# Expert stage of an attention and mixture-of-experts kernel: five rounds of 15 tiles, loop or written out

## What was changed

All five rounds are written out on every engine, with constants in the waits. The two extra columns of the table, which held the expert numbers of the last two tiles of the round before, go, as those registers are carried over in the written-out code. The increments of the semaphore `passed` (one for each GELU, one for each tile's scatter), which nothing waits for, go too.

```diff
-        tileE = sb("tileE", [1, NT // W, W + 2], I32)
-        tileR = sb("tileR", [1, NT // W, W + 2], I32)
+        tileE = sb("tileE", [1, NT // W, W], I32)
+        tileR = sb("tileR", [1, NT // W, W], I32)
...
-        def alone(eng):
...
-            eng.sem_inc(passed, 1)
...
                     for table_, a in ((tileE, 0), (tileR, P)):
-                        nc.vector.tensor_copy(table_[:, :, 0:W], p_tile[:, a:a + NT].rearrange(
+                        nc.vector.tensor_copy(table_[:, :, :], p_tile[:, a:a + NT].rearrange(
                             "p (r k) -> p r k", k=W)).then_inc(tab_done, 1)
-                        for b in range(2):
-                            nc.vector.tensor_copy(table_[:, 1:NT // W, W + b],
-                                                  p_tile[:, a + W - 1 - b:a + NT - 1 - b:W]).then_inc(tab_done, 1)
-                    nc.vector.memset(tileE[:, 0, W:W + 2], 0).then_inc(tab_done, 1)
...
             def entry(i, c):
-                at = table[0:1, i, c:c + 1] if isinstance(i, int) else \
-                    table[0:1, bass.ds(i, 1), c:c + 1].rearrange("p r k -> p (r k)")
                 return nc.values_load_multi_w_load_instructions(
-                    at, engines=[kind], min_val=low, max_val=high,
+                    table[0:1, i, c:c + 1], engines=[kind], min_val=low, max_val=high,
...
-            def round_of(i, first, last):
-                which = {}
+            which = {}
+            for i in range(NT // W):
                 if kind == PE:
-                    which = {-1: entry(i, W), -2: entry(i, W + 1)}
+                    which = {c - W: which[c] for c in which if c >= W - 2}
                 for c in range(W):
                     which[c] = entry(i, c)
-                    body(i, c, which, first, last)
-            round_of(0, True, False)
-            round_of(1, False, False)
-            with eng.Fori(2, NT // W - 1) as i:
-                round_of(i, False, False)
-            round_of(NT // W - 1, False, True)
+                    body(i, c, which, i == 0, i == NT // W - 1)
...
-                        alone(act)
...
-                    alone(pool)
...
-                with pool.Fori(1, NT // W) as i:
+                for i in range(1, NT // W):
                     for c in range(W):
                         body(i, c, False, False)
```

More of the change, by code:

```diff
@@ L183, in xattn_ffn_kernel @@
         p_ty = p_y
-        passed = sem("passed")
         wu_in = sem("wu_in")
@@ L1265, in _, with tiles @@
                         down(n, 1)
-        def tiles(eng, kind, table, low, high, body):
+        def tiles(kind, table, low, high, body):
             def entry(i, c):
-                at = table[0:1, i, c:c + 1] if isinstance(i, int) else \
-                    table[0:1, bass.ds(i, 1), c:c + 1].rearrange("p r k -> p (r k)")
                 return nc.values_load_multi_w_load_instructions(
-                    at, engines=[kind], min_val=low, max_val=high,
+                    table[0:1, i, c:c + 1], engines=[kind], min_val=low, max_val=high,
                     skip_runtime_bounds_check_because="the table is made of numbers in this range")[1][0]
-            def round_of(i, first, last):
-                which = {}
+            which = {}
+            for i in range(NT // W):
                 if kind == PE:
-                    which = {-1: entry(i, W), -2: entry(i, W + 1)}
+                    which = {c - W: which[c] for c in which if c >= W - 2}
                 for c in range(W):
                     which[c] = entry(i, c)
-                    body(i, c, which, first, last)
-            round_of(0, True, False)
-            round_of(1, False, False)
-            with eng.Fori(2, NT // W - 1) as i:
-                round_of(i, False, False)
-            round_of(NT // W - 1, False, True)
+                    body(i, c, which, i == 0, i == NT // W - 1)
         assert NT % W == 0
@@ L1303, in body @@
                         "(h p) r -> p h r", p=P)).then_inc(tm_in[c], 16)
-                tiles(sp, mybir.EngineType.SP, tileR, 0, PADROW, body)
+                tiles(mybir.EngineType.SP, tileR, 0, PADROW, body)
             @block.tensor
@@ L1325, in down @@
                     pe.wait_ge(tlo_done, t + 1)
-                    if not (isinstance(i, int) and t == 0):
+                    if not (t == 0):
                         pe.wait_ge(ty_done, t)
@@ L1351, in body @@
                         down(i, c, e)
-                tiles(pe, PE, tileE, 0, E - 1, body)
+                tiles(PE, tileE, 0, E - 1, body)
             @block.scalar
@@ L1359, in high @@
                     act.wait_ge(thid_done, KR * t + KR)
-                    if not (isinstance(i, int) and t < R):
+                    if not (t < R):
                         act.wait_ge(typ_done, t - R + 1)
@@ L1379, in body @@
                         high(i, c)
-                tiles(act, mybir.EngineType.Activation, tileE, 0, E - 1, body)
+                tiles(mybir.EngineType.Activation, tileE, 0, E - 1, body)
             @block.vector
@@ L1423, in body @@
                         outy(i, c, first)
-                tiles(dve, mybir.EngineType.DVE, tileE, 0, E - 1, body)
+                tiles(mybir.EngineType.DVE, tileE, 0, E - 1, body)
             @block.gpsimd
```

## The computation

```python
x = x + birwkv(layernorm(x), ctx, ctx, w, u)          # 8192 tokens, 128 channels
xf = layernorm(x).reshape(-1, 128)
ys = geglu(xf @ Ws1 + bs1) @ Ws2 + bs2                # shared expert
logits = (xf @ Wr + br) / 1.5
top_val, top_idx = top_k(logits, 2)                   # 2 of 12 experts for each token
w = weights(softmax(top_val), top_idx)
h = einsum('nd,edh->enh', xf, We1) + be1[:, None, :]  # 12 experts, 2 * 384 columns
yE = einsum('enh,ehd->end', geglu(h), We2) + be2[:, None, :]
yr = einsum('end,ne->nd', yE, w)
x = x + (ys + yr)
```

## Baseline

| | us |
|---|---|
| median time of 3 runs | 610.48 |
| time of the profiled execution | 611.79 |
| its span | 610.0 |
| TensorE matmul busy | 440.9 (72%) |
| TensorE weight load busy | 355.6 (58%) |
| VectorE busy | 424.4 (70%) |
| ScalarE busy | 317.1 (52%) |
| GpSimd busy | 327.7 (54%) |

### Its profile

How to read it: one execution, slowest core, us unless ns; L and a number is a source line. 1 busy time by engine, 2 the same in 40 slices (tenths; PEclk the granted TensorE clock), 3 DMA queues, 4 the chain that set the end, 5 groups by cost and what they waited for, 6 DMA issues and landing times. The chain is left out here.

```text
span 610.0 us, 16193 instructions
## 1 busy us (share of the span) xinstructions
PE 440.9 (72%) x4814; PEld 355.6 (58%) x4815; DVE 424.4 (70%) x1106; ACT 317.1 (52%) x572; POOL 327.7 (54%) x322
## 2 busy tenths in 40 slices
PE   5688406566445778995599999999998999998000
PEld 2277305465324445663489889978876888996000
DVE  3779986577775666755378888877756777886092
ACT  3473557645256676641266666756654656664000
POOL 4522303777774777762026676666763666676100
PEclk9897757558669789997789999999998999999555
DMA  8940200222120554246244454534432333210299
GB/s 224 257 106 2 88 27 27 84 89 80 59 87 27 165 157 126 86 125 176 47 67 90 97 93 90 92 86 80 70 72 55 74 80 70 55 42 14 108 420 298
DMA packets 115706, 62.38 MB, mean 102 GB/s; under 512 B 67635, under 2 KB 108817, under 8 KB 114608
## 3 DMA queue, kind: packets, MB, share of 16 engines
q1 hardware_dynamic: 106736, 44.51, 29.7%
q0 software_dynamic: 8896, 16.94, 9.2%
HBM read 24.54 MB, written 24.28 MB: 80 GB/s over the span
## 5 line engine op out<-in xcount | busy, mean ns | idle before, releaser
L1432 POOL DMA_INDIRECT expert_out<-dens,ct x150 | 167.3, 1115 | 119.5 <-issue 73.9
L467 POOL DMA_INDIRECT sorted_rows<-rows,slot x128 | 129.5, 1011 | 71.8 <-issue 49.9
L1374 ACT ACTIVATE xn<-p_nd,vcol 128x256 f32<-128x256 f32 x150 | 69.9, 467 | 65.4 <-PE p_nd L1321 62.8
L1413 DVE SCALAR_TENSOR_TENSOR ex<-p_ga,vup,xn 128x256 f32<-128x256 f32 x150 | 72.1, 481 | 33.3 <-ACT xn L1374 20.8
L1337 PE MATMUL p_cy<-region,rows 128*128 x450 | 90.1, 223 | 0.0
L1338 PE MATMUL p_cy<-region,rows 128*128 x450 | 89.2, 220 | 0.0
L1336 PE MATMUL p_cy<-region,rows 128*128 x450 | 87.5, 222 | 1.9 <-DVE dens L1392 1.9
L1402 DVE SCALAR_TENSOR_TENSOR rows<-ex,rows 128x768 f16<-128x768 f32 x75 | 71.9, 958 | 14.9 <-ACT rows L1363 9.5
L1363 ACT ACTIVATE rows<-ex 128x768 f16<-128x768 f32 x75 | 63.1, 842 | 5.3 <-DVE ex L1413 3.2
L1121 PE MATMUL p_xT<-identh,rows 128*128 128x128 f16 x128 | 15.1, 291 | 55.2 <-DVE rows L817 50.4
L1374 ACT ACTIVATE xn<-p_cy,vcol 128x256 f32<-128x256 f32 x75 | 35.6, 475 | 35.8 <-PE p_cy L1321 33.6
(11 more groups left out here) (239 smaller groups left out, 1164.3 us busy)
## 6 DMA issues: line engine op xcount, KB each, us to landing
region<-expert_out SPq DMA_DIRECT2D x8, 1024.0 KB, 12.3
wst<-in_L_ffn_We_dram SPq DMA_DIRECT2D x12, 384.0 KB, 3.7
ct<-in_ctx_dram SPq DMA_DIRECT2D x8, 512.0 KB, 6.5
acc<-in_x_dram SPq DMA_DIRECT2D x8, 512.0 KB, 7.4
rows<-rows SPq DMA_DIRECT2D x8, 512.0 KB, 3.8
out_dram<-acc SPq DMA_DIRECT2D x8, 512.0 KB, 6.1
expert_out<-dens,ct POOLq DMA_INDIRECT x150
wst<-in_L_ffn_We_dram SPq DMA_DIRECT2D x12, 192.0 KB, 4.2
```

The source lines that it names most:

```text
L467: pool.indirect_dma_start(out=sorted_d, out_offset=bass.IndirectOffsetOnAxis(ap=slot[:, k, j, m:m + 1], axis=0), in_=rows[:, k, j, m, :], ...
L1374: nc.scalar.activation(tgl[:, k, :], p_tg[k][:, 0:S], ACT.Gelu, scale=DOWN, bias=vcol[:, bass.ds(e * (2 * KR) + KR + k, 1)]).then_inc(tgl_ ...
L1413: nc.vector.scalar_tensor_tensor(thid[:, c % R, k, :], p_ta[k][:, 0:S], vup[:, bass.ds(e * (2 * KR) + k, 1)], tgl[:, k, :], ALU.add, ALU.m ...
L1432: pool.indirect_dma_start(out=y_d, out_offset=bass.IndirectOffsetOnAxis(ap=tmeta[:, c, h, 1:2].bitcast(U32), axis=0), in_=tyo[:, c % R, h, ...
```

## On the chip

Change in run time: -3.1%.

The kernel after takes 591.81 us (median of 4 runs, 590.91 to 592.62), the kernel before beside it 610.61 us: a ratio of 0.9691, 95% interval 0.9674 to 0.9708. It is 18.8 us faster, and the prediction's range (596.5 to 604.0 us) lies above it.

The account below looks back on a forecast made before the run. TensorE was taken to bound the expert stage. Savings of 5.9 + 5.0 + 1.6 = 12.5 us at most, less 1.5 us for stops in straight code, gave 610.5 - 11 = 599.5 us, range 596.5 to 604.0.

Parts of the forecast that it names:

- TensorE bounds the stage at full clock, and loop tiles are slow because of register arithmetic and computed waits: Expert stage: TensorE busy 29.45 of 30 us in round 1; loop tiles 3.41 and 3.33 us against 3.20.
- the hole: Between the two loop rounds, 440 to 470 us: 272 matmuls, 66 fewer than its neighbours' mean, put at 5.9 us.
- Loop tiles will cost what a tile of round 1 did: Rounds 2 and 3: written out, about 28 undisturbed tiles each save 0.17 us, 5 us in all.
- The back branch, entry and exit of the loop: Loop of rounds 2 and 3: written out, losses go: 5.9 us at back branch, 1.0 at entry, 0.6 at exit.
- Straight code will have small stops of its own: Written-out rounds: long straight code may have small stops, so 1.5 us is taken off the gain.
- The table operations and the unused increments: Five small VectorE operations on the tables, and marks on ScalarE and GpSimd: a few tenths at best.
- The strongest way to the other side: Rival: the 5.7 us stop is code fetching, stays, and two more appear: 617 us; slower overall given 0.04.

Follow-up runs that it names:

- loop on four engines: Kernel before with GpSimd's loop written out and unused increments dropped on ScalarE and GpSimd; other four engines keep the loop of rounds 2 and 3: 606.62 us.

## Review

### Why the prediction had the direction right and the sum too small

The change made the kernel 18.8 us faster (610.6 to 591.8 us), where 11 us were forecast. The runs form a ladder between the two kernels, one part at a time, by their medians:

| from | to | us saved |
|---|---|---|
| before, 610.4 | GpSimd's loop written out, unused increments gone, 606.6 | 3.8 |
| that | branches of the other four engines' loop gone, 603.0 | 3.6 |
| that | computed waits and computed table addresses replaced by constants, 593.7 | 9.3 |
| that | two extra columns and their reads gone (kernel after), 591.8 | 1.9 |

The kernels were timed in three groups, and the kernel before took 610.6, 610.4 and 609.8 us in them, so a step can be off by about 1 us (an estimate from these three).

The main cause is the third step, the register values behind the waits and table reads of the loop's two rounds, worth 9.3 us. Rounds 2 and 3 took 52.7 and 52.0 us with register values and 47.8 and 47.6 us with constants, without a branch in either. Put back singly into the kernel after, the computed waits cost 7.0 us and the computed table addresses 4.9 us; together they cost 9.3. That they overlap is not shown: the growth of rounds 2 and 3 in the profiles is 5.4 and 3.6 us singly and 9.2 us together, which adds up. TensorE bounds the stage, and its stream of instructions is one of those that get longer: it started 337 matmuls in 30 us of round 2 with both and 366 with neither. Its weight loads waited for nothing that the profile shows for 10.9 us in 32 waits with both, and for 3.1 us in 4 with neither. So most of the cost of both can be seen in TensorE's own stream, but with the computed waits alone these waits come to 2.5 us only, and how much the register operations of each engine count for wasn't tried.

Step by step, as the prediction had it:

- *TensorE bounds the stage at full clock, and loop tiles are slow because of register arithmetic and computed waits.* Right, and computed table addresses have a part in it. The granted clock was 1.00 in both passes of the loop before and after (0.94 in the stretch with the hole), and the branches have no part in the rate of the first pass (338 matmuls in 30 us with them, 337 without).
- *Loop tiles will cost what a tile of round 1 did, 3.20 us, which gives 5.0 us.* The term is 28 tiles at 0.17 us, and it was mis-sized most: with constants they cost 3.13 us, and the step brought 9.3 us. Round 1 of the kernel before was a bad yardstick, since it carried costs of its own that the change also removes (it went from 49.1 to 47.1 us), and the 28 undisturbed tiles left out what computed values cost at the starts of rounds, where the kernel with register values and no branch started 319 matmuls in 30 us instead of 337 (with constants and the same table reads 357 instead of 366).
- *The back branch, entry and exit of the loop are worth 5.9 + 1.6 us.* Too high. The branches alone were worth 3.6 us. VectorE's wait of 5.69 us was theirs (a kernel that keeps all of the loop but the branches has none like it), and TensorE stood 2.62 us for VectorE's product at its end, but at the start of a round computed values and two more table reads also slow TensorE, and the tiles of the second pass ran somewhat faster in the loop than written out (50.6 against 52.0 us for round 3), which takes part of the gain back. The loop moved one packet of code in 30 us there and the written-out code six; whether that is why wasn't tried.
- *Straight code will have small stops of its own, 1.5 us.* It has not, and no row had shown such stops (the 1.5 us was the author's guess): the first four rounds take 47.1 to 47.4 us each, and between 310 and 530 us TensorE, ScalarE and VectorE have no wait of over 0.5 us for which the profile shows no cause.
- *The table operations and the unused increments are worth a few tenths at best.* Wrong. The extra columns cost 1.9 us, mainly through TensorE's two reads at each start of a round (four waits of 0.7 to 0.8 us), while the prediction counted only VectorE's operations on them. GpSimd's loop and the increments cost 3.8 us by the medians and 2.8 us within the stage by the profiles, and the prediction had no term for GpSimd's loop; which of the two costs it wasn't tried.
- *The strongest way to the other side: the stop is the fetching of code, and more code brings more stops.* The first half has support, though no proof that the fetch itself was waited for: a hint on the branch removed the wait of 5.69 us, and with it every packet of code between 445 and 500 us. The second half fell: code without branches ran with no such stop, though four packets of code came between 448 and 462 us of the kernel after, and it moved 77 in all where the kernel before moved 74. With the branch VectorE waited 5.69 and 6.43 us; the straight rounds have no wait like it.

The misses on register values and on branches pull against each other (9.3 for 5.0, 3.6 for 7.5). What carried the time below the range was the 5.7 us (1.9 + 3.8) of the columns, GpSimd's loop and the increments, put at a few tenths, and the 1.5 us taken off for stops that did not come. Together (4.3 - 3.9 + 5.7 + 1.5) that is 7.6 of the 7.8 us between forecast and measurement.

### What to carry to other kernels

Where an engine with no slack runs from a loop, count what the loop puts into every engine's stream: the register operations behind each computed wait and address, and the extra loads that carry values across the back edge. Here those cost more (9.3 us over the two loop rounds and 1.9 us at four starts of a round) than the one visible hole at the branch (3.6 us). Take the target rate from a stretch that has none of these costs, not from a neighbour that shares some.

### What the runs showed of the hardware

At the branch back of the loop of one round VectorE waited 5.69 us (kernel before) and 6.43 us (loop on four engines), and with a hint for that branch it had no such wait (longest between 440 and 470 us: 2.13 us, for TensorE). Behind the loop other stops then came (3.0 us on ScalarE with its input ready), and the time did not change (ratio 0.9996). Two more register loads from a table at the start of a round, at constant addresses, showed as 0.7 to 0.8 us of wait on TensorE's weight loads each time. Register values behind waits and table reads lowered the matmuls that TensorE starts from 366 to 337 in 30 us, at a granted clock of 1.00 in both cases. And the written-out stage of 75 tiles, 2850 matmuls, ran without such a stop (no wait without a shown cause of over 0.5 us on TensorE, ScalarE or VectorE between 310 and 530 us): its first four rounds took 47.1 to 47.4 us each.
